# Column slots, value placement and block order in the first edge sort of a graph layer kernel

## What was changed

The normalised rows of the next pair are made ahead of the table of the pair before. Only the tables of the first four pairs (`EARLY`) are made ahead of the sort; all masks are counted beside the first, and the ranks beside the other three. The other nine groups of table products stand at fixed columns inside the sort. The first sort is unrolled, has twelve slots for columns instead of eight, with the extra ones in a buffer that the gathers use later, and sums into two of four banks. Its lane one-hots are made four columns at a time. In every fifth column ScalarE does nothing: VectorE makes two tile one-hots, each multiplied by a value, and TensorE takes the plain lane one-hot. The sums' columns are zeroed by ScalarE instead of GpSimd, and the edges come in two pieces (112 and 13 partitions).

```diff
-COUNTS = (25, 24)
-RANKS = (12, 12, 12, 13)
-assert sum(COUNTS) == NB and sum(RANKS) == NB and len(COUNTS + RANKS) == PAIRS
+RANKS = (16, 17, 16)
+EARLY = len(RANKS) + 1
+GROUPS = 4 * PAIRS + 1
+assert sum(RANKS) == NB and EARLY < PAIRS and COLS0 % LB == 0
+def late_at(g):
+    return 3 + 5 * (g - 4 * EARLY)
+assert late_at(GROUPS - 1) + 5 < COLS0 // LB
...
+    psS = [(psP, psQ), tuple(psV)]
...
-    xT = [LV[:, n * 4 * D:(n + 1) * 4 * D].bitcast(F32) for n in range(2)]
...
-    here = sb("here", [P, 3 * GR], F32)
-    posh, tfh, v1h = (here[:, n * GR:(n + 1) * GR] for n in range(3))
+    xT = [S[:, n * 4 * D:(n + 1) * 4 * D].bitcast(F32) for n in range(2)]
+    spare = [G2[:, n * GW:n * GW + 2 * D] for n in range(GR)]
...
+    def by_values(k):
+        return k % VEVERY == VEVERY - 1
+    def lane_slots0(k, n):
+        q = k % KR1
+        return LH[0:EP, q * P:(q + n) * P] if q < KR else spare[0][0:EP, (q - KR) * P:(q - KR + n) * P]
+    def value_slot0(k, n):
+        q = k % KR1
+        return (LV[0:EP, (2 * q + n) * P:(2 * q + n + 1) * P] if q < KR else
+                spare[1 + (q - KR) // 2][0:EP, (2 * (q % 2) + n) * P:(2 * (q % 2) + n + 1) * P])
+    def tile_slot0(k, n):
+        q, tiles = k % KR1, CHUNKS[0][3]
+        if n:
+            return spare[7 + k // VEVERY % 4][0:EP, 0:tiles]
+        return HT[0:EP, q * TMAX:q * TMAX + tiles] if q < KR else spare[3 + q - KR][0:EP, 0:tiles]
...
+        for part in (slice(0, ESPLIT), slice(ESPLIT, EP)):
+            sp.dma_start(srci[part, :], src.rearrange("(p t) -> p t", p=EP)[part, :]).then_inc(s_edge, 16)
+            sp.dma_start(dsti[part, :], dst.rearrange("(p t) -> p t", p=EP)[part, :]).then_inc(s_edge, 16)
...
-        pool.memset(XA[:, :].rearrange("p (b w) -> p b w", w=RW)[:, :, 0:AGW], 0.0).then_inc(s_agg, 1)
...
+        act.wait_ge(s_z32, 1)
+        act.activation(XA[:, :].rearrange("p (b w) -> p b w", w=RW)[:, :, 0:AGW],
+                       zero32[:, 0:1].unsqueeze(2).to_broadcast([P, NB, AGW]), ACT.Copy).then_inc(s_agg, 1)
...
-        n = NB // (2 * LD)
-        for i in range(n):
+        def normals(i):
             for h in range(2):
                 std(h, LD, i * 2 + (h + 1))
             for h in range(2):
                 normal(h, LD, (i * 2 + h) * LD, i * 2 + (h + 1))
-            if i == 0:
-                act.wait_ge(s_w2m, 1)
-                act.activation(parts[:, 1:2], parts[:, 1:2], ACT.Sqrt).then_inc(s_w2r, 1)
+        def table_of(i):
             for g in range(4 * i, 4 * i + 4):
                 turned(g, 2)
                 if g == 0:
...
                 if g > 4 * i:
                     high(g - 1, 2)
             high(4 * i + 3, 2)
-        std(0, 1, 2 * n + 1)
-        normal(0, 1, NB - 1, 2 * n + 1)
-        turned(4 * n, 1)
-        high(4 * n, 1)
+        normals(0)
+        act.wait_ge(s_w2m, 1)
+        act.activation(parts[:, 1:2], parts[:, 1:2], ACT.Sqrt).then_inc(s_w2r, 1)
+        for i in range(1, EARLY):
+            normals(i)
+            table_of(i - 1)
+        for i in range(EARLY, PAIRS):
+            normals(i)
+        std(0, 1, 2 * PAIRS + 1)
+        normal(0, 1, NB - 1, 2 * PAIRS + 1)
+        table_of(EARLY - 1)
 
         act.wait_ge(s_pc, 7)
-        def values(i, k0, mine):
...
-        with act.Fori(0, COLS0 // CU) as i:
-            values(i, 0, lambda j: j % VSHARE != VSHARE - 1)
+        for col in range(COLS0):
+            for g in range(4 * EARLY, GROUPS):
+                if col == LB * (late_at(g) + 1):
+                    turned(g, 1 if g == GROUPS - 1 else 2)
+                if col == LB * (late_at(g) + 3):
+                    high(g, 1 if g == GROUPS - 1 else 2)
+            if col % LB == 0:
+                act.wait_ge(s_lh, col + LB)
+            if by_values(col):
+                continue
+            for n, v in enumerate((v1, v2)):
+                ins = act.activation(value_slot0(col, n), lane_slots0(col, 1), ACT.Copy, scale=v[0:EP, col:col + 1])
+            ins.then_inc(s_lv, 1)
...
-            if i < len(COUNTS):
-                b0, n = sum(COUNTS[:i]), COUNTS[i]
-                for b in range(b0 + n * part // 4, b0 + n * min(part + 1, 4) // 4):
+            if i == 0:
+                for b in range(NB * part // 5, NB * (part + 1) // 5):
                     counted(0, b, psP)
-                if i == len(COUNTS) - 1 and part == 4:
+                if part == 4:
                     place(0, psQ)
             else:
-                b0, n = sum(RANKS[:i - len(COUNTS)]), RANKS[i - len(COUNTS)]
+                b0, n = sum(RANKS[:i - 1]), RANKS[i - 1]
                 for b in range(b0 + n * part // 5, b0 + n * (part + 1) // 5):
                     ranked(0, b, (psP, psQ))
-        n = PAIRS
-        for i in range(n):
+        for i in range(EARLY):
             table_of(i, lambda part: first_chunk(i, part))
-        turn(4 * n, NB - 1, 1)
-        table(4 * n, 1)
-        pe.wait_ge(s_tc, 4 * n + 1)
+        pe.wait_ge(s_cp, NB)
         clear(0)
-        with pe.Fori(0, COLS0 // CU) as i:
-            for j in range(CU):
-                col = i * CU + j
-                if j % CW == 0:
-                    pe.wait_ge(s_lv, col + CW)
-                    pe.wait_ge(s_ht, col + (CW + GR))
-                column(col, j % KR, CHUNKS[0][3])
+        for col in range(COLS0):
+            for g in range(4 * EARLY, GROUPS):
+                nb = 1 if g == GROUPS - 1 else 2
+                if col == LB * late_at(g):
+                    turn(g, 2 * g, nb)
+                if col == LB * (late_at(g) + 2):
+                    table(g, nb)
+            if not by_values(col):
+                pe.wait_ge(s_lv, col + 1 - col // VEVERY)
+            if col % CW == 0:
+                pe.wait_ge(s_ht, col + CW)
+            column0(col)
...
-        def pair(i, back):
+        def lows(i):
+            for h in range(2):
+                low(h, LD, i * 4 + 2 * h + 1)
+        def pair(i, back=None):
 
             v.wait_ge(s_x, i * 16 + 32)
             for h in range(2):
                 stats(h, LD, lambda j: xcols(i * (2 * LD) + (h * LD + j)))
-            if back:
-                for h in range(2):
-                    low(h, LD, i * 4 + (2 * h - 3))
+            if back is not None:
+                lows(back)
+            if i:
+                v.wait_ge(s_xn, 2 * i)
             for h in range(2):
                 scale(h, LD, i * 2 + (h + 1))
 
         def last():
             v.wait_ge(s_xl, 16)
             stats(0, 1, lambda j: xcols(NB - 1))
+            v.wait_ge(s_xn, 2 * n)
             scale(0, 1, 2 * n + 1)
-            for h in range(2):
-                low(h, LD, 4 * (n - 1) + 2 * h + 1)
-            low(0, 1, 4 * n + 1)
...
-        for i in range(PAIRS):
-            if i:
-                pair(i, True)
-            if i < len(COUNTS):
-                for b in range(sum(COUNTS[:i]), sum(COUNTS[:i + 1])):
-                    mask_of(0, b, b)
-                if i == 0:
-                    v.wait_ge(s_parts, 1)
-                if i == len(COUNTS) - 1:
-                    step(v.memset(mcoli[:, :], 0))
-                    place(0, psP, psQ)
-            else:
-                j = i - len(COUNTS)
-                for r in range(sum(RANKS[:j]), sum(RANKS[:j + 1])):
-                    rank(0, r, (psP, psQ))
+        pair(1)
+        for b in range(NB):
+            mask_of(0, b, b)
+        v.wait_ge(s_parts, 1)
+        step(v.memset(mcoli[:, :], 0))
+        place(0, psP, psQ)
+        for j, many in enumerate(RANKS):
+            pair(j + 2, j)
+            if j + 1 == len(RANKS):
+                for i in range(EARLY + 1, PAIRS):
+                    pair(i)
+                last()
+            for r in range(sum(RANKS[:j]), sum(RANKS[:j + 1])):
+                rank(0, r, (psP, psQ))
         for r in range(NB, NB + RB0):
             rank(0, r, (psP, psQ))
-        last()
         v.wait_ge(s_cp, NB)
         for _ in split(COLS0, pos):
             pass
-        def sort(i, tiles=T0, share=VSHARE):
...
-        with v.Fori(0, COLS0 // CU) as i:
-            sort(i)
+        step(v.tensor_copy(lane16[0:EP, 0:COLS0], tli[0:EP, 0:COLS0]))
+        lows(EARLY - 1)
+        wait()
+        for k in range(0, COLS0, LB):
+            tiles = CHUNKS[0][3]
+            for u in range(2 * EARLY, 2 * PAIRS + 1):
+                if k == LB * (late_at(min(2 * u + 1, GROUPS - 1)) + 5):
+                    low(u % 2, 1 if u == 2 * PAIRS else LD, 2 * u + 1)
+            v.wait_ge(s_col, max(k + LB + KR - KR1, 1))
+            v.tensor_tensor(lane_slots0(k, LB).rearrange("p (j n) -> p j n", n=P),
+                            iota_t[0:EP, 0:P].unsqueeze(1).to_broadcast([EP, LB, P]),
+                            lane16[0:EP, k:k + LB].unsqueeze(2).to_broadcast([EP, LB, P]),
+                            ALU.is_equal).then_inc(s_lh, LB)
+            for j in range(LB):
+                c = k + j
+                if by_values(c):
```

(63 more changed lines are left out.)

## The computation

```python
xn = _layernorm(x, axis=-1)
# inside the neighbour layer: dst = edge_index[0], nbr = edge_index[1], with edge_index = stack([src, dst])
agg = jax.ops.segment_sum(x[nbr], dst, num_segments=n)      # x here is xn
cnt = jax.ops.segment_sum(jnp.ones((nbr.shape[0],), x.dtype), dst, num_segments=n)
mean = agg / jnp.maximum(cnt, 1.0)[:, None]
return x @ W1.T + b1 + mean @ W2.T + b2
...
x = x + _L0_gnn_ref(xn, ...) + _L0_mix_ref(xn[None], ...)[0]
x = x + _L0_ffn_ref(_layernorm(x, axis=-1)[None], ...)[0]
```

## Baseline

| what | value |
|---|---|
| median of 3 runs | 2139.8 us (2136.44 to 2140.73) |
| profiled execution | 2139.9 us, span 2138.3 us |
| PE, DVE, ACT, POOL busy over the span | 1593.7, 1387.2, 721.3, 1036.1 us |
| memset of the sums' columns on POOL (L413), from 2.90 us | 10.61 us |
| cast of `iota_t` on DVE (L782), from 2.99 us | 10.79 us |
| start of the first sort's first copy (L1021); of its decoding (L985) | 175.05 us; 361.04 us |
| first gather (L439) | 364.92 us |

### Profiler output for the unedited kernel

One profiled execution on the slowest core, in us unless ns is written; L12 is line 12 of the kernel. 1 busy time (PEld: TensorE's weight loads), 2 busy tenths in 40 slices (PEclk: granted clock), 3 DMA queues, 4 the chain that ended last, 5 costly groups with the idle time before them and its releaser, 6 DMA issues. The chain is left out here.

```text
span 2138.3 us, 26245 instructions
## 1 busy us (share of the span) xinstructions
PE 1593.7 (75%) x6551; PEld 889.5 (42%) x6551; DVE 1387.2 (65%) x4056; ACT 721.3 (34%) x2020; POOL 1036.1 (48%) x1021
## 2 busy tenths in 40 slices
PE   4666887677878777365555658888676699999997
PEld 3552332233333333022222224554365466666665
DVE  7568998789999998366656555555465144444444
ACT  3336997004877776000000001111064122222221
POOL 2001001777777777777777777777425111111111
PEclk9788999767999999555555557667555799999999
DMA  5117000333333333933333344444844422222200
GB/s 167 40 40 295 31 0 15 100 101 96 94 97 97 99 97 99 99 110 103 103 101 103 102 114 130 123 121 128 102 155 168 133 89 89 97 92 92 91 23 5
DMA packets 89183, 210.70 MB, mean 99 GB/s; under 512 B 20627, under 2 KB 49849, under 8 KB 86081
## 3 DMA queue, kind: packets, MB, share of 16 engines
q0 software_dynamic: 51888, 138.08, 24.8%
q1 hardware_dynamic: 35496, 70.56, 9.7%
q10 hardware_dynamic: 1680, 0.67, 0.2%
HBM read 163.98 MB, written 49.89 MB: 100 GB/s over the span
## 5 line engine op out<-in xcount | busy, mean ns | idle before, releaser
L902 DVE TENSOR_TENSOR XA<-XA,bank 128x257 f32 x880 | 369.0, 419 | 345.0 <-PE bank L657 319.5
L439 POOL DMA_INDIRECT G<-xn_parts,idx x440 | 443.0, 1007 | 277.7 <-DVE srcl L994 143.9
L439 POOL DMA_INDIRECT w<-xn_parts,idx x440 | 451.3, 1026 | 134.1 <-issue 134.1
L656 PE MATMUL bank<-G,S 128*128 128x257 f16 x440 | 154.8, 352 | 165.2 <-DMA G<-xn_parts,idx 140.4
L1582 POOL DMA_INDIRECT out<-ob,tok x64 | 66.6, 1040 | 401.7 <-DVE ob L1568 399.0
L656 PE MATMUL bank<-w,S 128*128 128x257 f16 x440 | 152.6, 347 | 138.8 <-DMA w<-xn_parts,idx 124.0
L529 ACT ACTIVATE LV<-LH,v 125x128 f16<-125x128 f16 x600 | 182.9, 388 | 189.5 <-DVE LH L1063 189.2
L1506 PE MATMUL bank<-w,ht 128*117 128x256 f32 (+1 forms) x1024 | 223.7, 379 | 0.0
L1495 PE MATMUL bank<-xt,w 128*128 128x468 f32 (+1 forms) x512 | 215.3, 579 | 0.8 <-ACT xt L1520 0.8
L1506 PEld LDWEIGHTS bank<-w,ht 128*117 128x117 f32 (+1 forms) x1024 | 188.8, 186 | 30.5 <-issue 0.4
L1530 ACT ACTIVATE ht<-bank,b1c 128x468 f32<-128x468 f32 (+1 forms) x128 | 85.7, 670 | 333.8 <-PE bank L1495 333.8
(11 more groups left out here) (225 smaller groups left out, 2542.9 us busy)
## 6 DMA issues: line engine op xcount, KB each, us to landing
w<-f SPq DMA_DIRECT2D x16, 1024.0 KB, 7.4
expert_rows<-G SPq DMA_DIRECT2D x7, 2048.0 KB, 21.3
xb<-expert_rows SPq DMA_DIRECT2D x8, 1028.0 KB, 11.4
xb<-expert_rows SPq DMA_DIRECT2D x8, 939.7 KB
G<-xn_parts,idx POOLq DMA_INDIRECT x440, 2.8
w<-xn_parts,idx POOLq DMA_INDIRECT x440, 2.8
XA<-x SPq DMA_DIRECT2D x6, 1024.0 KB, 5.7
xn_parts<-G POOLq DMA_DIRECT2D x12, 512.0 KB, 3.7
```

Source lines behind the costliest of these rows:

```text
L439: pool.indirect_dma_start(g[:, o:o + 2 * D], None, tab, bass.IndirectOffsetOnAxis(ap=idx[:, t:t + 1], axis=0)).then_inc(s_g[t % RING], 16)
L656: pe.matmul(psA[t % AR][:, 0:AGW], lhs, g[:, o + D:o + 2 * D + 1], start=True, stop=True)
L902: v.tensor_tensor(XA[:, ds(o, AGW)], XA[:, ds(o, AGW)], psA[t % AR][:, 0:AGW], ALU.add).then_inc(s_ev, 1)
```

## Forecast, written ahead of the run

Ahead of the sort the order of work was taken to bound the kernel, no engine being full; in the sort, nearly full engines. 41 + 4 - 8 = 37 us off gave 2103 us, range 2084 to 2124.

## Timing with the edit

The kernel now needs 1.6% less time.

The changed kernel takes 2104.75 us, median of 4 runs (2103.07 to 2105.83), against 2139.45 us (2136.44 to 2140.73): a ratio of 0.9837, 95% interval 0.982 to 0.9855, so 34.7 us or 1.6% faster. The profiled execution took 2104.35 us, its span 2102.7 us, 35.6 us under the span of before.

The account below looks back on a forecast made before the run.

Parts of the forecast that it names:

- Start: Start of the kernel: constants no longer wait behind GpSimd's 10.6 us memset, but ScalarE gets that fill; 4 us gained.
- Stretch ahead of the sort: Normalising, node table and first ranking, before the sort: rows made a pair ahead and tables moved out, about 107 us, 41 less.
- The step that failed: Ahead of the sort: most of TensorE's 45.6 us in seven waits for ScalarE's normalised rows goes, shortening the stretch.
- Sort: First sort, 179 us before: three nearly full engines handing over through twelve slots lose some; 187 us, 8 more.
- ScalarE's price: In the sort: 564 scalings at 0.296 us, 167 us, plus an estimated 11 for nine late tables: 178 us.
- Dearer value one-hots, the way to slower: In the sort: value one-hots grow from 0.22 to 0.68 us, preamble gains only 15; kernel 2170 us; chance of slower 0.04.
- What follows the sort: Everything after the sort: claimed unchanged, adding nothing to the forecast gain.

## Review

### Why the total was right and two of its terms were not

The forecast was 2103 us and the measured time 2104.75 us, against 2139.45 us before. That it came so close is luck: the stretch ahead of the sort gained 19.3 us less than forecast, the sort gained 13.5 us more, and what follows the sort, which was to stay, gained 4.1 us. The stretch ahead of the sort runs here from the first square root of the normalisation to the sort's first instruction (150.6 us before, 129.0 us after), the sort from there to the first cast that decodes it (186.0 and 180.5 us).

**Main cause of the gain.** The table work of two pairs and the last block left a stretch in which it cost most of its time, and went into a sort whose new form had room for it. The new form is the larger part: with the sort's old form put back alone (eight slots, lane one-hots one by one, ScalarE scaling in every column), the sort took 193.1 us instead of 180.5, and the kernel 2122.9 us instead of 2104.75 us, which is 18.1 us of the 34.7 us by these medians and 14.9 us by the profiled spans. With the two pairs' tables put back ahead of the sort alone (the ranks spread over five groups for it), the stretch took 146.8 us instead of 129.0, while the sort fell only to 169.8 us, and the kernel took 2112.0 us, 7.2 us more. These amounts depend on each other and are not a sum.

**Start, forecast 4 us earlier.** Right: the first square root came 4.3 us earlier, at 20.10 us, and with the zero fill back on GpSimd alone it returned to 24.43 us and the sort's decoding came 3.6 us later. The kernel then took 2109.0 us, a difference too small for its runs to show by themselves.

**Stretch ahead of the sort, forecast 41 us less.** It was 21.7 us less. The step that failed took TensorE's 45.6 us of waiting for normalised rows for time on the path: with most of it gone, the stretch was to fall by nearly as much. The waits did fall, to 6.7 us, but with the rows made as late as before alone they came back to 32.7 us, the stretch grew by only 0.9 us and the kernel took 2104.6 us, the same as with the change. Other waits took their place: with the change TensorE waits 28.0 us for VectorE's rank copies, 3.8 us before, and its idle time in the stretch as a whole is 53.5 us, 56.7 us before. What shortened the stretch is the table work that left it: TensorE is busy 18.5 us less there (25 us less was forecast), and the two pairs' tables put back alone lengthen it by 17.8 us, with VectorE's waits for rank products rising by 16.1 us, from 27.5 us (35.9 us before). About 3 us of the 21.7 us have no run of their own.

**Sort, forecast 8 us longer.** It was 5.5 us shorter. Three sizes were off. The sort of before was counted as 179 us, but from its first copy to its decoding it took 186.0 us, 3.6 of them a copy that a GpSimd memset held up at its very start. About 9 us were added to the fullest engine's work for the hand-over between three nearly full engines; 5.7 us were lost, ScalarE being busy for 174.8 of 180.5 us. And ScalarE was put at 178 us, 3.2 too many. With eight slots alone the sort took 190.5 us with ScalarE busy for 177.1, so the hand-over does cost time, and the twelve slots took most of that away. VectorE was put at about 165 us (196 us of work, scaled by 179/218, is 161) and was busy 170.3 us, TensorE at 171 and was busy 165.3 us; neither is fuller than ScalarE. ScalarE's price was right: a scaling took 301 ns of busy time (113.9 us over 378 of the 564) against 296 forecast, and twelve in a row took 3.60 us, which is about 292 ns from start to start (3.60 us less one of 0.39 us, over eleven):

```profile
252.28 3.60 ACT L563 ACTIVATE LV<-LH,v 125x128 f16<-125x128 f16 x12
```

The Trainium skill, page "ScalarE: Activation LUTs", section "What ACT_TABLE_LOAD costs", gives 186 ns + 0.833 ns an element, about 93 ns for a pointer operand, and 93 ns of overlap; an estimate from that for 128 elements is 386 ns each and 293 ns apart. The trace agrees, with a mean of 390 ns and about 292 ns apart.

**Dearer value one-hots, the way to slower.** The fear was that a tile one-hot with a value, 392 columns wide, would cost 0.68 us and make the kernel slower than before. It took 374 ns, against 331 ns for a plain one.

**What follows the sort, forecast unchanged.** It took 4.1 us less. Over the seven kernels traced with the change or a part of it, whose work behind the decoding is the same, this part took 1769.5 to 1776.6 us, so the difference is hardly more than this stage varies by. No run tells what made it.

Left open: how much of the table work that still stands between the ranks is on the path. A run that thinned those products lowered the granted clock from 0.77 to 0.54 and the time stayed, which says nothing on it. An order that does a pair's tables first and its ranks after them was not tried. How much of the old sort form's cost is in its eight slots and how much in its 30 additional scalings is only bounded: eight slots alone cost the sort 9.9 us, the whole old form 12.6 us. The last block's table in the sort, the unrolled sort, the masks counted beside the first pair and the edges in two pieces had no run of their own.

### What to carry to other kernels

A long wait of one engine is not yet time on the path: see what the engine that it waits for was doing, and whether other waits would take its place; here 26 us of such waiting (6.7 us to 32.7 us) could be put back and the stretch grew by 0.9 us. The busy and idle time of any engine add up to the stretch, so such a sum does not show which engine holds it; putting one thing back does. Where several engines are nearly full and hand work around a ring, price the fullest engine, and test the depth of the ring by itself: here eight slots instead of twelve made the sort 9.9 us longer, though the fullest engine had only 2.2 us more to do. A sum of terms that comes out right can still be wrong in its terms, and only marks in the trace tell.

### What the runs showed of the hardware that was not expected

Less work on TensorE can leave its time as it was. With the table products of three pairs cut to 2 columns of 256, the granted clock from 50 to 145 us was 0.54 of full speed instead of 0.77, near the lower of its two levels (1.2 and 2.4 GHz). Before that, from 27 to 50 us, TensorE had been as busy in both kernels (17.7 and 18.0 of 23 us, at full clock). The rank products, unchanged in themselves, took 505 ns instead of 371 ns, and the stretch ahead of the sort took 129.4 us instead of 129.0. One trace shows this; in the five other kernels with one thing put back or resized, all table products whole, the clock of that window was 0.75 to 0.77. The mean clock over the whole kernel was 0.782 to 0.787 in the four runs with the thin products and 0.796 to 0.799 in the four of the change.

In three places a VectorE instruction that ran beside a large GpSimd memset lasted about as long as the memset. The timeline of the kernel before at the opening of its sort:

```profile
175.29 3.56 DVE L1023 COPY here<-tf 125x16 f32 x1
175.31 3.51 POOL L428 MEMSET G<- 128x4096 f32 x1 [1.49 <-DMA xn_parts<-G]
```

and of the kernel after, where the same memset falls inside the sort, with three one-hots of an undisturbed stretch ahead of it:

```profile
231.28 0.78 DVE L1081 TENSOR_SCALAR HT<-iota_t,tf 125x392 f16<-125x392 f16 x3
...
251.94 4.12 DVE L1081 TENSOR_SCALAR HT<-iota_t,tf 125x392 f16<-125x392 f16 x3
...
251.97 3.51 POOL L460 MEMSET G<- 128x4096 f32 x1 [1.48 <-DMA xn_parts<-G]
```

A copy of 16 columns, 0.17 us elsewhere in that sort, took 3.56 us, and three one-hots 4.12 us instead of 0.78; the cast of 10.8 us at the start of the kernel before, beside a memset of 10.6 us, became 0.41 us once the fill was on ScalarE, and took 10.79 us again with the fill alone put back on GpSimd. The Trainium skill, page "GPSIMD Engine Reference", section "Key points", says that GpSimd shares its SBUF interfaces with VectorE, with contention for instructions in a two-port mode or with two SBUF inputs. The trace agrees as far as these three cases go, though its rows do not tell the mode of an instruction and none of the three reads two tensors. The copy and the cast ended within 0.3 us of the memset's end, the group of three one-hots 0.6 us after it, about what two of the three take.
